# First mixture of experts: blocks of the chosen pairs in place of every expert for every token

## The edit

Each token's two chosen pairs (token, expert) are now rows. While attention runs, the routing of a batch that attention has finished is computed, spread over the two batches after it: normalised rows, logits, the two largest logits, and for each pair a slot in its expert's region of a DRAM buffer, from a count of the pairs before it. GpSimd scatters the rows (128 values, a weight and the number of the answer) to the slots by indirect DMA. The buffer is first filled with empty rows. A table computed on VectorE says which expert and which 128 rows each of 39 blocks has; TensorE's and SyncE's queues read it into registers. A block loads its rows, computes both layers of its one expert with tokens on the output partitions (the biases are further products), and scatters its answers to a second DRAM buffer; empty rows are skipped there. At the end both answers of every token are loaded and added to X. The split of the second mixture's first weights moves from beside the first mixture to the decoder.

```diff
+ROW = D + 2
+BLK = 128
+CAP = B * N
+EB = CAP // BLK
+NB1 = 16
+NB = (2 * B * N + E * (BLK - 1)) // BLK
+NB2 = NB - NB1
...
+                if hp == 0 and routed == 2:
+                    pe.wait_ge(s("v_done"), b * (PAIRS // 2) + 1)
+                    pe_route_ranks(pe, b - 2, bV, 32)
+                if hp == 0 and final:
+                    pe_counts(pe, bV, 64)
+                if hp == 6 and routed:
+                    pe.wait_ge(s("v_done"), (b + 1) * (PAIRS // 2))
+                    pe_route_logits(pe, b - 1, bV)
...
-                if 3 <= hp < 6 and not first:
-                    dve_stats(dve, X, (b - 1) * QB, QB, CHUNKS + b - 1, (s("tail_done"), b), (hp - 3,))
+                if hp == 3 and not first:
+                    dve_stats(dve, X, (b - 1) * QB, QB, G_ATT + b - 1, (s("tail_done"), b))
+                if routed and hp == (2 if final else 5):
+                    dve_bias_rows(dve, b - 1)
+                if final and hp == 5:
+                    dve_bias_rows(dve, b)
+                if hp == 6 and routed:
+                    dve_route_choice(dve, b - 1, bV)
+                if hp == 0 and routed == 2:
+                    dve_route_slots(dve, b - 2, bV, 32)
+                if final and hp == 0:
+                    dve_table_counts(dve, 0, bV, 64)
+                if final and hp in (0, 1, 2):
...
+                if hp == 3 and routed:
+                    pool_rstd(pool, (b - 1) * QB, QB, G_ATT + b - 1)
+                if hp == 7 and routed:
+                    route_choice(pool, b - 1)
+                if hp == 0 and routed == 2:
+                    pool_route_weight(pool, b - 2)
+                if hp == 1 and routed == 2:
+                    route_slots(pool, b - 2, PAY, PIDX)
+                if hp in (2, 4) and routed == 2:
+                    pool_route_scatter(pool, b - 2, hp // 2 - 1, PAY, PIDX)
...
+        def dve_route_choice(dve, r, bank):
+
+            c = s("dve_chain")
+            dve.wait_ge(s("lr_ready"), r + 1)
+            dve.tensor_tensor(RLG[:, :, :], bank[:, 0:QB * E].rearrange("p (t e) -> p t e", e=E),
+                              BRB[:, :].unsqueeze(1).to_broadcast([128, QB, E]), ALU.add).then_inc(s("lr_done"), 1)
+            waits_alone(dve, s("ident_ready"), (s("lr_done"), ONE + r + 1))
+            for t in range(QB):
+                i = dve.max(out=TOP[:, t, :], in_=RLG[:, t, :])
+            i.then_inc(c, 1)
+            waits_alone(dve, s("ident_ready"), (c, r * DC + 1))
+            for t in range(QB):
+                i = dve.max_index(out=WHICH[:, t, :], in_max=TOP[:, t, :], in_values=RLG[:, t, :])
+            i.then_inc(c, 1)
+            dve.tensor_tensor(DIFF[:, :], TOP[:, :, 1], TOP[:, :, 0], ALU.subtract).then_inc(c, 1)
+            dve.wait_ge(c, r * DC + 3)
+            full = [128, QB, 2, E]
+            dve.tensor_copy(CHOICE[:, :, :], WHICH[:, :, 0:2]).then_inc(c, 1)
+            at_least(dve, s("pick_chain"), r * PC)
+            dve.wait_ge(c, r * DC + 4)
+            dve.tensor_tensor(PICK[:, :, :, :], CHOICE[:, :, :].unsqueeze(3).to_broadcast(full),
+                              IOTAE[:, :].unsqueeze(1).unsqueeze(1).to_broadcast(full), ALU.is_equal).then_inc(c, 1)
+
+        def route_choice(eng, r):
+
+            c = s("pick_chain")
+            step = [r * PC]
+
+            def then(i):
+                i.then_inc(c, 1)
+                step[0] = step[0] + 1
+                waits_alone(eng, s("ident_ready"), (c, step[0]))
+
+            waits_alone(eng, s("ident_ready"), (s("dve_chain"), (r + 1) * DC))
+            eng.tensor_copy(CARRY[:, 0, :], CARRY[:, QB, :]).then_inc(c, 1)
+            step[0] = step[0] + 1
+            then(eng.tensor_tensor(SELM[:, :, :], PICK[:, :, 0, :], PICK[:, :, 1, :], ALU.add))
+            for t in range(QB):
+                then(eng.tensor_tensor(CARRY[:, t + 1, :], CARRY[:, t, :], SELM[:, t, :], ALU.add))
+
+        def pool_route_weight(pool, r):
+            waits_alone(pool, s("ident_ready"), (s("dve_chain"), (r + 1) * DC))
+            pool.tensor_tensor(DEXP[:, :], EULER[:, 0:QB], DIFF[:, :], ALU.pow).then_inc(s("pow_done"), 1)
+            waits_alone(pool, s("ident_ready"), (s("pow_done"), 3 * r + 1))
+            pool.tensor_scalar(DINV[:, :], DEXP[:, :], 1.0, None, ALU.add).then_inc(s("pow_done"), 1)
+            waits_alone(pool, s("ident_ready"), (s("pow_done"), 3 * r + 2))
+            pool.tensor_tensor(DINV[:, :], DINV[:, :], MINUS[:, :], ALU.pow).then_inc(s("pow_done"), 1)
...
+        def pool_route_scatter(pool, r, half, pay, pidx):
+            waits_alone(pool, s("fill_done"), (s("pick_chain"), (r + 1) * PC), at=16)
+            for w in range(2):
+                pool.indirect_dma_start(out=XG, out_offset=bass.IndirectOffsetOnAxis(pidx[:, half, w:w + 1].bitcast(u32), 0),
+                                        in_=pay[:, half, w, :], in_offset=None).then_inc(s("xg_done"), 16)
...
+            for i in range(NB):
+                if i == 0:
+                    sp.wait_ge(s("table_chain"), TC)
+                    sp.wait_ge(s("xg_done"), 16 + 16 * 2 * QB * 6)
+                if i == NB1:
+                    sp.wait_ge(s("table_chain"), 2 * TC)
+                    sp.wait_ge(s("xg_done"), 16 + 16 * 2 * QB * B)
+                g = sp.value_load(TG[0:1, i:i + 1], min_val=0, max_val=E * EB + SPARE - 1)
+                if i >= XBUF:
+                    sp.wait_ge(s(f"y_stored{i % YBUF}"), 16 * ((i - XBUF) // YBUF + 1))
+                sp.dma_start(XB[i % XBUF], XG[ds(g * BLK, BLK), :]).then_inc(s(f"xb_loaded{i % XBUF}"), 16)
...
+            for k in range(CHUNKS):
+                for w in range(2):
+                    if w == 1 and k >= 2:
+                        sp.wait_ge(s("m0_chunk_done"), ONE + 2 * k - 2)
+                    sp.dma_start(YL[w][k].rearrange("p (t d) -> p t d", d=D),
+                                 YD[w * CAP + k * W:w * CAP + (k + 1) * W, :].rearrange("(t p) d -> p t d", p=128)
+                                 ).then_inc(s(f"y_loaded{k}"), 16)
...
+        def pe_block_x(pe, i):
+            pe.wait_ge(s(f"xb_loaded{i % XBUF}"), 16 * (i // XBUF + 1))
+            at_least(pe, s("lo_done"), i - 1)
+            pe.transpose(bX[i % 2][:, 0:BLK], XB[i % XBUF][:, 0:D], ident[:, :]).then_inc(s("xt_ready"), 1)
+
+        def pe_block_up(pe, i, e):
+            pe.wait_ge(s("lo_done"), i + 1)
+            at_least(pe, s("act_done"), i - 1)
+            w = ds(e * 2 * H, 2 * H)
+            for k, (l_, r_) in enumerate(((XH, W1HI[0]), (XL, W1HI[0]), (XH, W1LO[0]))):
+                pe.matmul(bU[i % 2][:, :], l_[i % 2], r_[:, w], start=k == 0, stop=False)
+            pe.matmul(bU[i % 2][:, :], SEL, BIAS1[:, ds(e * 2 * H, 2 * H)], start=False, stop=True).then_inc(s("up_ready"), 1)
+
+        def pe_block_turn(pe, i):
+            pe.wait_ge(s("act_done"), i + 1)
+            at_least(pe, s("atc_done"), i - 1)
+            for j in range(2):
+                l = pe.transpose(bH[i % 2][:, j * BLK:(j + 1) * BLK], ACTB[i % 2][:, j * BLK:(j + 1) * BLK], ident[:, :])
+            l.then_inc(s("at_ready"), 1)
+
+        def pe_block_down(pe, i, e):
+            pe.wait_ge(s("atc_done"), i + 1)
+            at_least(pe, s("yo_done"), i)
+            pe.matmul(bY[:, 0:D], SEL, BIAS2[:, ds(e * D, D)], start=True, stop=False)
+            for j in range(2):
+                l = pe.matmul(bY[:, 0:D], ATC[i % 2][:, j * BLK:(j + 1) * BLK], W2S[0][:, ds(e * 2 * D + j * D, D)],
+                              start=False, stop=j == 1)
+            l.then_inc(s("yp_ready"), 1)
...
+                if i < NB:
+                    if i in (0, NB1):
+                        pe.wait_ge(s("table_chain"), TC if i == 0 else 2 * TC)
+                    expert.append(pe.value_load(TE[0:1, i:i + 1], min_val=0, max_val=E - 1))
...
+            for i in range(NB + 2):
+                if 0 < i < NB:
+                    load(i + 1)
+                    pe_block_up(pe, i, expert[i])
+                if i + 2 < NB:
+                    pe_block_x(pe, i + 2)
+                if 1 <= i <= NB:
+                    pe_block_turn(pe, i - 1)
+                if i == 3:
+                    pe_route_transposed(pe, last, bR, 0, PAYL)
+                if i == 4:
+                    pe_route_logits(pe, last, bR)
+                if i == 7:
+                    pe_route_ranks(pe, last, bR, 32)
+                    pe_counts(pe, bR, 64)
+                if i >= 2:
+                    if i == 2:
+                        pe.wait_ge(s("ot_done"), B * PAIRS)
+                    pe_block_down(pe, i - 2, expert[i - 2])
+
+        def act_blocks(act):
+            last = B - 1
...
+            def hi(i):
+                act.wait_ge(s("xt_ready"), i + 1)
+                at_least(act, s("up_ready"), i - 1)
+                act.activation(XH[i % 2], bX[i % 2][:, 0:BLK], ACT.Copy).then_inc(s("hi_done"), 1)
+
+            def silu(i):
+                act.wait_ge(s("up_ready"), i + 1)
```

(161 more changed lines are left out.)

405 lines of the change are left out of this document (288 added, 117 removed).

## The program it belongs to

```python
def _L0_ffn_ref(x, W1, b1, W2, b2, Wr, br):          # first mixture
    logits = xf @ Wr + br
    topk_val, topk_idx = jax.lax.top_k(logits, K)     # K = 2
    scores = softmax(topk_val)
    h = einsum('nd,edh->enh', xf, W1) + b1[:, None, :]
    a, g = split(h, 2, axis=-1)
    act = silu(a) * g
    out_e = einsum('enh,ehd->end', act, W2) + b2[:, None, :]
    return sum(take_along_axis(out_e, topk_idx) * scores)
...
x = x + tanh(g_xattn[0]) * _L0_xattn_ref(_layernorm(x), ctx_1024, ...)   # 16 heads of 64, causal
x = x + tanh(g_ffn[0]) * _L0_ffn_ref(_layernorm(x), ...)
x = x + tanh(g_xattn[1]) * _L1_xattn_ref(_layernorm(x), ctx_1024, ...)   # decoder layer
x = x + tanh(g_ffn[1]) * _L1_ffn_ref(_layernorm(x), ...)                 # second mixture, same sizes
```

## The kernel as it stood

| quantity | value |
|---|---|
| median of three runs (lowest, highest) | 753.46 us (751.68, 753.91) |
| profiled execution: time, span | 753.68 us, 751.6 us |
| TensorE busy, share of the span | 678.8 us, 90% |
| VectorE busy | 481.2 us, 64% |
| ScalarE busy | 336.2 us, 45% |
| GpSimd busy | 217.5 us, 29% |
| HBM read, written | 12.88 MB, 1.05 MB |
| instructions | 15058 |

### Profiler output for the unedited kernel

The page is one execution under the profiler, slowest core; times in us unless marked ns, Lnnn a source line. Parts: engine busy times, 40 slices in busy tenths (PEclk is TensorE's granted clock), DMA queues, the critical chain, the costliest instruction groups (busy, mean ns, idle before and its releaser), DMA issues. The chain is left out here.

```text
span 751.6 us, 15058 instructions
## 1 busy us (share of the span) xinstructions
PE 678.8 (90%) x4697; PEld 560.6 (75%) x4697; DVE 481.2 (64%) x1877; ACT 336.2 (45%) x958; POOL 217.5 (29%) x384
## 2 busy tenths in 40 slices
PE   2969999999898989879999999978898798999997
PEld 2757677777676767658888888857666587888886
DVE  3566666666666666555767776678753787576765
ACT  2646666666666656533323332256633222223221
POOL 4344444343434343500202013014444333000000
PEclk9999999999999999999999999989999799999999
DMA  8114000000000000000000001020000000000000
GB/s 227 14 32 131 16 7 21 0 21 0 21 0 21 0 15 1 16 1 1 29 2 14 14 14 29 1 57 0 2 1 1 0 1 1 15 1 14 0 16 15
DMA packets 17468, 14.49 MB, mean 19 GB/s; under 512 B 1624, under 2 KB 14480, under 8 KB 17424
## 3 DMA queue, kind: packets, MB, share of 16 engines
q1 hardware_dynamic: 14880, 12.62, 6.2%
q10 hardware_dynamic: 2544, 1.31, 0.6%
HBM read 12.88 MB, written 1.05 MB: 19 GB/s over the span
## 5 line engine op out<-in xcount | busy, mean ns | idle before, releaser
L427 ACT ACTIVATE ARENA<-ARENA,NEGM 128x128 f32<-128x128 f32 (+1 forms) x256 | 114.0, 447 | 99.4 <-DVE NEGM L516 99.4
L558 POOL TENSOR_SCALAR ARENA<-ARENA,RCP 128x128 f32<-128x128 f32 (+1 forms) x256 | 106.7, 437 | 172.1 <-DVE RCP L538 172.1
L848 PEld LDWEIGHTS bank<-W2S,ARENA 128*128 128x128 f32 x1024 | 123.3, 192 | 4.8
L848 PE MATMUL bank<-W2S,ARENA 128*128 128x128 f32 x1024 | 125.0, 276 | 0.0
L802 DVE SCALAR_TENSOR_TENSOR ARENA<-bank,WSL,ARENA 128x128 f32<-128x128 f32 x240 | 67.5, 344 | 50.0 <-PE bank L848 49.8
L833 PE MATMUL bank<-XTHI,SPLITS 128*128 128x512 f32 (+1 forms) x256 | 91.4, 419 | 7.5 <-DVE ARENA L750 7.5
L906 ACT ACTIVATE ARENA<-bank,COLS 128x512 f32<-128x512 f32 x64 | 44.0, 688 | 95.2 <-PE bank L833 94.9
L906 ACT ACTIVATE ARENA<-bank 128x512 f32<-128x512 f32 x64 | 38.3, 599 | 106.3 <-PE bank L833 105.9
L516 DVE CUSTOM_DVE_ANT_0 ARENA<-bank,MB 128x128 f32<-128x128 f32 (+1 forms) x256 | 75.6, 350 | 14.0 <-PE bank L265 13.7
L290 PE MATMUL bank<-ARENA 128*64 128x256 f32 (+1 forms) x512 | 55.7, 337 | 15.6 <-DVE ARENA L434 13.6
L244 PEld LDWEIGHTS bank<-SPLITS 128*128 128x128 f32 x384 | 49.9, 190 | 26.4 <-issue 25.7
(11 more groups left out here) (177 smaller groups left out, 1224.6 us busy)
## 6 DMA issues: line engine op xcount, KB each, us to landing
W1RAW<-in_L_ffn_W SPq DMA_DIRECT2D x8, 256.0 KB, 2.6
CS<-in_ctx SPq DMA_DIRECT2D x8, 128.0 KB, 2.2
X<-in_x ACTq DMA_DIRECT2D x4, 256.0 KB, 10.6
W1RAW<-in_L_ffn_w_gate SPq DMA_DIRECT2D x8, 128.0 KB, 2.1
W1RAW<-in_L_ffn_w_up SPq DMA_DIRECT2D x8, 128.0 KB, 2.2
out_x<-X SPq DMA_DIRECT2D x4, 256.0 KB, 2.3
RAW<-in_L_xattn_Wq SPq DMA_DIRECT2D x2, 256.0 KB, 6.4
RAW<-in_L_xattn_Wk SPq DMA_DIRECT2D x2, 256.0 KB, 7.8
```

Of the source, the lines that this page charges most:

```text
L427: act.activation(SP[k][:, c:c + w], SP[k][:, c:c + w], ACT.Exp, bias=NEGM[k][:, i:i + 1], scale=-1.0, accum_out=RSUM[k][:, i:i + 1]).then_ ...
L558: last = pool.tensor_scalar(SP[k][:, c:c + w], SP[k][:, c:c + w], RCP[k][:, i:i + 1], 1.0, ALU.mult, ALU.mult)
L848: l = pe.matmul(P[4 + e % 2][:, t * D:(t + 1) * D], HT[e % 2][:, j, t * T:(t + 1) * T], W2S[m][:, (2 * e + j) * D:(2 * e + j + 1) * D], st ...
```

## A guess before measuring

The prediction took the first mixture to be bound by TensorE, on the path that sets the end. Its terms: 753 - 165 + 90 + 14 + 12 + 4 = 708 us, range 675 to 745.

## On the chip

Slower: a run takes 4.9% more time than it did.

The kernel after the change takes 785.64, 789.77 and 793.6 us in three runs; the ratio to the kernel before is 1.0486, 95% interval 1.0461 to 1.0511. One much longer run of each kernel (2630.2 us before, 1471.63 us after) is left out of this as disturbed. The prediction was 708 us, range 675 to 745. The profiled execution of the kernel after is the slowest of the three, so sums from its trace come out some 3 us above the ratio (40 us against 37).

A forecast was written before the change was run, and what follows sets the result against it.

The forecast's parts named there:

- 39 blocks of 2.3 us: First mixture: blocks replace its 32 steps, about 1.7 us each on TensorE, put at 2.3 us with hand-offs, 90 us in all.
- 14 us for the answers: Before the decoder: answers reach DRAM, are read again (2 MB) and added, about 14 us with nothing beside them.
- 12 us given back in attention: Attention: routing adds small VectorE operations and, on GpSimd, two powers and four scatters per batch; 12 us allowed over the batches.
- 4 us in the decoder: Decoder: the second mixture's weight split moves into its GpSimd queue, costing 4 us.
- The forecast's own way to the other side: Blocks: indirect scatters or TensorE-queue register reads take some 4 us per block, 156 us for blocks, about 775 us; slower 0.10.

## Looking back

### Why the prediction was wrong

**What was forecast.** The forecast was 708 us against 753: the first mixture's 165 us of products replaced by 39 blocks of 2.3 us (90 us) and 14 us for the answers, with 12 us given back in attention for routing and 4 us in the decoder. Cutting the traces at the same events, the mixture and its answers went from 167.2 to 122.0 us, the decoder and second mixture from 259.9 to 266.3 us, and attention, up to the first product of the mixture, from 324.5 to 403.5 us. The sum is the 40 us by which the profiled execution became slower; by the runs it is 37.

**The step that failed: 12 us for the routing in attention.** It measured 79 us. The 12 us were an allowance that no row priced. The forecast named the routing's operations and said that little of them fits beside a TensorE that is 94% busy; for waits, for the splitting of the biases on VectorE and for TensorE's clock (0.90 in attention instead of 1.00) it put nothing, and it didn't ask where each new wait stands in VectorE's queue. That queue feeds the softmax of every head pair, and TensorE stood idle behind its waits. Of the 79 us, by the times at which the first block began, 30.0 went with the reuse of one buffer, a further 21.5 with the splitting of the biases, and 27.5 are left.

**The main cause.** The rows of a batch are written into a single buffer from which the scatters of the batch before it read, and the last two of these scatters are issued on GpSimd in the same head pair in which VectorE is to write the buffer. VectorE waits 4.4 to 4.8 us in each of six batches (27.0 us in all) until they have landed in DRAM, and TensorE stands idle up to 5.6 us behind it. With two buffers used in turn (rows, slot numbers and the count of scatters doubled) and the same work, the kernel took 761.2 us, 1.0086 of the time before instead of 1.0486: about 30 of the 37 us of loss. The same scatters, issued at the same places, then cost no wait on VectorE; it was the reuse of the buffer and not the time of the scatters.

**The second cause.** Four VectorE operations per batch that split the biases lengthen one head pair by 2.95 us (4.07 to 7.02 between two of VectorE's reciprocals). With them and their loads left out, in the one run that was made, blocks began 8.8 us earlier; with two buffers in place they began 21.5 us earlier, and the kernel went from 761.2 to 737.4 us, 0.9778 of the time before. The two gains more than add, and the traces show the clock as a reason. After 5.6 us of idling, eight products took 1.55 us at a granted clock of 0.50 that took 0.87 at 1.00 some 6 us later. After a wait of 2.2 us, 20 products took 3.95 us at 0.57 where the wait for the scatters was still there, and 2.41 us at 1.00 after the same wait where it was gone. About 300 matmuls of a batch were busy for 40.4 us at a granted clock of 0.89 in the changed kernel, and for 36.1 us at 1.00 with both costs gone.

**What is left.** Without both costs attention still ends 27.5 us later than before (352.0 against 324.5 us), more than twice the allowance of 12. With the choice of the two experts left out too, it ended 7.0 us earlier. The rest shows as longer intervals on VectorE where small operations were put (rows 0.8, statistics 1.0, slots 0.5 us per batch) and in the last batch, 37.6 us between its first and last reciprocals against 29.4 before, where part of the table of the blocks is computed; none of these was tried alone, so their causes stay open.

**What was right.** The blocks: 1.90 to 2.09 us each where nothing was missing, against 2.3 forecast; all 39, with the last head pairs of attention among them, two waits for rows from DRAM (4.1 and 2.9 us) and a clock of 0.93, took 102 us against 90. **What was mis-sized a little:** the answers, 19.9 us against 14, with TensorE all but idle, and the decoder, 6.4 us against 4; neither term had been worked out from a row.

**The forecast's own way to the other side** was scatters or register reads of some 4 us per block. It didn't happen: blocks came 1.90 to 2.09 us apart with their register reads in place, a scatter of answers took GpSimd 0.98 us, and GpSimd was idle 38.9 us waiting for ScalarE's answers. The time ended on the slower side for another reason.

### What to carry to other kernels

When work is spread over an engine's queue that others wait for, look at each new wait and at who issues what it waits for, and when: a buffer that is refilled in the same step in which its last reader is issued costs what stands before the reader on its own engine, its issue and its landing (here 4.4 to 4.8 us a batch, of which 1.6 us lay behind the end of the last issue in the batch shown), however little work it is. Give such a buffer a second copy first, then count operations. And price a stall on TensorE at more than its length, since the products after it may run at the lower clock: here it was seen after some waits of 2.2 us and not after others, so look at the granted clock behind each.

### What was not expected of the hardware

A split of one partition's 128 biases on VectorE (L850) took 1.35 us in each of five batches in which GpSimd's split of a weight (L684) ran beside it, and that split itself took 1.70 us instead of 1.28. The three other times L850 took 0.27 us; it ran beside the end of GpSimd's softmax products there (L657), and in batch 1 those took 2.48 us against 1.68 in a later batch where no split of biases ran beside them. The timeline of the kernel after, in batch 1 and in a later batch:

```profile
89.29 2.48 POOL L657 TENSOR_SCALAR ARENA<-ARENA,RCP 128x128 f32<-128x128 f32 x4 [4.52 <-DVE RCP L620]
91.23 0.27 DVE L850 TENSOR_TENSOR SPLITS<-WT,SPLITS 1x128 fp32r<-1x128 f32 x1
91.75 1.28 POOL L684 TENSOR_TENSOR W1LO<-W1RAW,W1HI 128x512 fp32r<-128x512 f32 x1
...
236.12 1.70 POOL L684 TENSOR_TENSOR W1LO<-W1RAW,W1HI 128x512 f32 x1
236.61 1.35 DVE L850 TENSOR_TENSOR SPLITS<-WT,SPLITS 1x128 f32 x1
```

L850 and L684 both read two operands from SBUF. The Trainium skill, page "GPSIMD Engine Reference", section "Specifications", says that GpSimd shares its SBUF interfaces with VectorE and that they contend when a VectorE instruction has two SBUF inputs; these rows agree. With the bias splits left out, GpSimd's split took 1.26 to 1.28 us in each of the last seven batches. No run here kept the bias splits and moved them away from GpSimd's.
